# VectorE instead of GpSimd adds the kept residual to the FFN result

### What does this kernel compute?

```python
x = x + _layernorm(attn(_layernorm(x), ...))        # two branches of 8-token windows, LePE, proj, inner norm
x = x + _layernorm(ffn(_layernorm(x), ...))
# ffn: gate = silu(x @ w_gate * s_gate); up = x @ w_up * s_up; (gate * up) @ w_down * s_down
```

### What does the change do?

The four adds of `finish_add` (two steps of two) are issued by VectorE with the same waits, the same operands and the same signal. In the common list they stand where they stood, so on VectorE they come between the steps that it has before and after them: in STEADY after `pv_sum` a 0 and ahead of `pv_sum` a 1.

```diff
@@ block.gpsimd
-            def finish_add(t, u, bank):
-                pool.wait_ge(x1_done, t + 1)
-                for q in range(2 * u, 2 * u + 2):
-                    pool.wait_ge(y_norm, NQ * t + q + 1)
-                    nc.gpsimd.tensor_tensor(y[:, q, :], y[:, q, :], x1[:, q, :], ALU.add).then_inc(y_sum, 1)
-
...
-                        "finish_add": finish_add, "fuse_lo": fuse_lo})
+                        "fuse_lo": fuse_lo})
@@ block.vector
+            def finish_add(t, u, bank):
+                dve.wait_ge(x1_done, t + 1)
+                for q in range(2 * u, 2 * u + 2):
+                    dve.wait_ge(y_norm, NQ * t + q + 1)
+                    nc.vector.tensor_tensor(y[:, q, :], y[:, q, :], x1[:, q, :], ALU.add).then_inc(y_sum, 1)
+
...
-                       "scales": scales, "finish_last": finish_last, "finish_add_last": finish_add_last})
+                       "scales": scales, "finish_last": finish_last, "finish_add_last": finish_add_last,
+                       "finish_add": finish_add})
```

### What did one profiled run look like?

One profiled execution on the slowest core, in us unless ns is written; L12 is line 12 of the kernel. 1 busy time (PEld: TensorE's weight loads), 2 busy tenths in 40 slices (PEclk: granted clock), 3 DMA queues, 4 the chain that ended last, 5 costly groups with the idle time before them and its releaser, 6 DMA issues.

```text
span 1112.0 us, 13901 instructions
## 1 busy us (share of the span) xinstructions
PE 932.1 (84%) x4423; PEld 511.2 (46%) x4423; DVE 890.0 (80%) x1135; ACT 603.9 (54%) x907; POOL 697.9 (63%) x497
## 2 busy tenths in 40 slices
PE   5633538999889988999899988999899979889995
PEld 4432424555445544554445545454455543434442
DVE  4999997899798988899789988899889989642213
ACT  2546646655385646756475747655565635523422
POOL 2556555777479755876578756976487757632422
PEclk9856869999899999999999999999999999999997
DMA  6000310004002300023002400122002300230101
GB/s 163 22 17 3 97 37 16 16 23 115 1 1 76 95 20 0 22 73 94 0 0 75 113 0 0 48 81 59 1 1 76 77 0 1 76 76 1 38 1 38
DMA packets 78441, 45.93 MB, mean 41 GB/s; under 512 B 39616, under 2 KB 72384, under 8 KB 78400
## 3 DMA queue, kind: packets, MB, share of 16 engines
q1 hardware_dynamic: 73536, 45.10, 14.4%
q10 hardware_dynamic: 4864, 0.32, 0.3%
HBM read 28.63 MB, written 16.78 MB: 41 GB/s over the span
## 4 chain that ended last, share of the span: by engine, by line
PE 26%; DVE 26%; issue 17%; POOL 16%; ACT 13%; POOLq 0%; DVEq 0%; ACTq 0%
DVE prod L1088 10%; PE ps_gate L632 8%; PE ps_up L632 5%; PE ps_acc L656 4%; POOL sum L929 4%; PE ps_w L597 3%; POOL flo L982 3%; POOL xl L900 2%; DVE probs L1097 2%; ACT xb L736 2%; POOL o L977 2%; DVE attn L1097 2%; DVE xlo L1214 1%; POOL frs L885 1%; DVE fuse L1221 1%
## 5 line engine op out<-in xcount | busy, mean ns | idle before, releaser
L1088 DVE TENSOR_TENSOR prod<-ps_x,qkvl 128x2048 f32<-128x2048 f32 x128 | 290.5, 2282 | 8.2 <-ACT ps_x L761 7.7
L632 PE MATMUL ps_gate<-xhi,wg 128*128 128x512 f16 x512 | 198.7, 388 | 21.4 <-DVE xlo L1214 12.0
L982 POOL TENSOR_TENSOR flo<-fuse,fhi 128x512 f16<-128x512 f32 x128 | 148.9, 1166 | 92.4 <-ACT fhi L829 92.2
L632 PE MATMUL ps_up<-xhi,wu 128*128 128x512 f16 x512 | 196.3, 383 | 8.7 <-DVE fuse L1221 8.7
L632 PE MATMUL ps_gate<-xlo,wg 128*128 128x512 f16 x512 | 198.9, 388 | 0.0
L920 POOL TENSOR_TENSOR sum<-prod 128x1024 f32<-128x1024 f32 x64 | 150.7, 2361 | 75.6 <-DVE prod L1088 54.7
L632 PE MATMUL ps_up<-xlo,wu 128*128 128x512 f16 x512 | 195.7, 382 | 0.0
L929 POOL TENSOR_TENSOR sum<-prod 128x1024 f32<-128x1024 f32 x64 | 151.3, 2369 | 67.3 <-DVE prod L1088 66.2
L823 ACT ACTIVATE gact<-ps_gate,sgate 128x512 f32<-128x512 f32 x128 | 87.5, 684 | 157.3 <-PE ps_gate L632 156.9
L1221 DVE SCALAR_TENSOR_TENSOR fuse<-ps_up,sup,gact 128x512 f32<-128x512 f32 x128 | 95.4, 746 | 95.1 <-PE ps_up L632 78.8
L597 PE MATMUL ps_w<-wqkvl,xt 128*128 128x256 f32 x448 | 123.6, 401 | 24.2 <-ACT xt L743 16.5
(11 more groups left out here) (168 smaller groups left out, 1451.5 us busy)
## 6 DMA issues: line engine op xcount, KB each, us to landing
xb<-in_L_attn_x SPq DMA_DIRECT2D x64, 128.0 KB, 2.7
xr<-in_L_attn_x SPq DMA_DIRECT2D x16, 512.0 KB
attn_rows<-ratt SPq DMA_DIRECT2D x16, 512.0 KB, 3.7
o<-attn_rows SPq DMA_DIRECT2D x32, 256.0 KB, 4.2
out_x<-o SPq DMA_DIRECT2D x14, 512.0 KB
x<-in_L_ffn_w_gate SPq DMA_DIRECT2D x1, 1024.0 KB, 5.5
xr<-in_L_ffn_w_up SPq DMA_DIRECT2D x1, 1024.0 KB, 8.3
out_x<-o SPq DMA_DIRECT2D x4, 256.0 KB
```

Source lines behind the costliest of these rows:

```text
L632: mm = nc.tensor.matmul(ps[:], w[:, k, :], xs[:, k, :], start=(k == 0 and part == 0), stop=(k == KB - 1 and part == 1))
L982: nc.gpsimd.tensor_tensor(flo[:, m % SPLITS, :], fuse[:, m % 2, :], fhi[:, m % SPLITS, :], ALU.subtract).then_inc(flo_done, 1)
L1088: nc.vector.tensor_tensor(prod[:, half].rearrange("p (s j k) -> p s j k", j=WIN, k=WIN), left[:, :, None, :].broadcast_to([P, 4 * WIN, WIN ...
```

### What were the times without the change?

| what | value |
|---|---|
| time, median of 3 runs | 1118.66 us (1116.5 to 1118.77) |
| profiled execution | 1114.17 us, span 1112.0 us |
| PE busy | 932.1 us (84%) |
| VectorE (DVE) busy | 890.0 us (80%) |
| GpSimd (POOL) busy | 697.9 us (63%) |
| ScalarE (ACT) busy | 603.9 us (54%) |
| chain that ended last | PE 26%; DVE 26%; issue 17%; POOL 16%; ACT 13% |

### Faster or slower?

Slower: a run takes 1.3% more time than it did.

The kernel took 1132.95 us (1130.7 to 1135.83 in 4 runs) against 1118.72 us before. The ratio is 1.0133 with a 95% interval of 1.0106 to 1.0161, so it is slower, by some 14 us.

The account below looks back on a forecast made before the run. No engine was taken to bound alone: VectorE, TensorE and GpSimd run near full. Five steady tiles 1.3 us shorter in all and 0.8 us lost in the ending list's tile gave about -0.5 us on 1118.66, so 1118.2 us, range 1111 to 1126.

Parts of the forecast that it names:

- the price of the add on VectorE: On VectorE an add takes 0.69 us alone and four take 2.6 us, read from the last tile.
- the tile of the ending list: VectorE gets the adds in two pairs between full work, with 0.85 us of idle time; 0.8 us of loss taken.
- delay: In a steady tile, 0.3 to 0.5 us of the four adds' 2.6 us on VectorE is left over.
- gain from relieving GpSimd: Steady tile: 4.95 us leaves GpSimd, its two sums come earlier, TensorE's 0.86 us wait goes; net 0.25 us shorter.
- The idle time of VectorE beside the adds: In a steady tile VectorE idles 0.69, 0.84 and 0.58 us, 2.11 us together, which takes most of the adds.
- The chain of waits through GpSimd's adds: Steady tile: ScalarE idles 2.67 us for GpSimd's adds before keeping the next residual; TensorE then idles 0.86 us behind.
- The rival: VectorE's own order paces the tiles throughout: six times 2.6 us added, 1134 us; slower by over 0.2% had chance 0.30.

### Why was the prediction wrong?

**The main cause.** On VectorE the add has both inputs in SBUF, and beside a GpSimd instruction of this kernel that reads SBUF it doesn't run: one of the two engines stands until the other's instruction is over. In the steady tiles the four adds fell on GpSimd's halving sum and two low halves and took 5.00 us instead of 2.48, and the low halves 1.6 us instead of 1.16. With an instruction of one SBUF input and the same 0.68 us in place of each add, the four took 2.46 us and the kernel 1114.81 us, a ratio to the kernel before of 0.9992 (0.9978 to 1.0005), where the change itself had 1.0133 (1.0106 to 1.0161). With the adds on VectorE and GpSimd's low halves held back in five tiles until they were done, the four took 3.08 us and the kernel 1122.45 us, a ratio of 1.0059 (1.0038 to 1.0079). Over the six groups that were slowed, the waiting inside the adds comes to five times 2.5 us and once 2.4 us, some 15 us, which is the size of the loss. That it is the second SBUF input, and not the write of 512 values, is supported by the scaling of the FFN result on VectorE: the same instruction and shape, with one input in PSUM, stays at 676 to 684 ns over 28 executions, one group of them beside a low half. The Trainium skill states the rule (SBUF — State Buffer, "Who interferes with whom"): a VectorE instruction with two SBUF inputs contends with a GpSimd instruction that reads SBUF. The same section calls the shared pair of ports an exclusive lock, and says that the order of issue decides who blocks. The traces here agree, by the 5.00 and 2.46 us of the two groups, and by the first add, which stood for 0.73 us until a sum that had started before it was over.

**The step that failed is the price of the add on VectorE.** The prediction took 0.69 us for one and 2.6 us for four from the adds of the last tile, where GpSimd has next to nothing to do. A row of that kind prices an instruction alone. Seven groups of four moved. The last ran with GpSimd idle and took 2.48 us, and each of the other six cost about twice that: 5.00 us in the five steady tiles, and 1.47 and 3.44 us for the two pairs in the tile of the ending list.

With the right price the sum has the right sign and most of the size. Per steady tile it had 0.3 to 0.5 us of delay, left of the 2.6 us after 2.11 us of VectorE's idle time, and against it a gain from relieving GpSimd, which its net of 0.25 us shorter puts at 0.55 to 0.75 us. With 5.00 us in the place of 2.6 the delay is 2.9 us, and with that gain the tile is 2.1 to 2.3 us longer. The tiles measured 3.1 us longer (126.2 against 123.0). The 0.8 to 1.0 us between the two stays open; the 0.8 us that the two low halves lost may have a part in it. In the tile of the ending list the same price gave 0.8 us of loss, and 4.5 us were measured (120.45 against 115.96).

**The trace of the kernel before had the warning.** The softmax's subtraction on VectorE also has two SBUF inputs and the same 128x512 f32 shape, and it runs among GpSimd's work (min/median/max ns):

```profile
L1116 DVE TENSOR_TENSOR probs<-probs,smax x32: 692/1294/2346, 43.0 to 937.8; 128x512 f32<-128x512 f32 x32
```

Its shortest is the 0.69 us of the add alone, its median 1294 ns, and its longest 2346 ns. The attention's product of 2048 elements, which reads its left side from PSUM (`ps_x`), has no such spread: its 128 executions took 2.27 to 2.29 us before, with a mean of 2282 ns, and 2281 ns after. The median of the subtraction would have put the four adds at 5.2 us.

**The idle time of VectorE beside the adds was real.** The prediction let 0.69, 0.84 and 0.58 us of idle time between VectorE's next steps, 2.11 us together, take most of the work. That is borne out: four one-input instructions of 2.46 us together cost nothing measurable.

**The gain from relieving GpSimd is too small to be told.** The prediction saw GpSimd hold the thread while it adds and TensorE idle 0.86 us behind, and took a steady tile to be 0.25 us shorter on balance. With the adds left out on both engines the kernel took 1113.91 us, a ratio of 0.9988 (0.9973 to 1.0003), so all that relieving GpSimd can bring is within 0.27%, 3 us in seven tiles. The run with one-input instructions is what the prediction had in mind, four short instructions on VectorE and no adds on GpSimd; it forecast -0.5 us, or a ratio of 0.9996, and that run had 0.9992. The interval holds both this gain and none. The chain of waits through GpSimd's adds was there, but it was no price of any size to set against the new one.

**The rival had the direction, and not the mechanism.** The prediction's way to a slower time was that VectorE paces the tiles throughout and six times 2.6 us are added, 1134 us. The measured 1132.95 us came close to it by luck, since doubled adds less the idle time are about as much as single adds without it. As a mechanism it is refuted by the one-input run, which has that same 2.5 us of work per tile and no loss.

**TensorE's clock moved, but doesn't carry the loss.** In the profile after, TensorE was granted 0.57 of full speed from 475 to 479 us, a stretch behind the adds in which the kernel before had 1.00 (0.5 is the 1.2 GHz level). VectorE's lag on the run with one-input instructions grew from 1.03 us ahead of the adds (458.84 against 457.81) to 3.57 us right behind them (464.89 against 461.32), and it was still 3.55 us at a product of gate and up behind that stretch (481.22 against 477.67), so the lower clock added nothing there. Over whole executions one of the changed kernel with a mean granted clock of 0.941 took 1133.82 us, and one of the one-input kernel with 0.941 took 1115.73 us. A second dip, from 414 to 420 us at the start of a tile's FFN, was deeper after (0.50) than before (0.72), and the one-input kernel had 1.00 there. It may hold the 0.6 us by which a steady tile lost more than the 2.5 us of waiting in the adds; that was not tried by itself.

### What carries over to other kernels?

Before moving work between VectorE and GpSimd, count the SBUF inputs of the VectorE instruction and look at what GpSimd runs beside it. Price the instruction from a row of the same kind amid the same neighbours, and read the minimum, median and maximum of a form: a median of nearly twice the minimum, on one shape, was here waiting that is booked as work. If it must be moved, GpSimd's queued work can be held back behind it, as long as it has idle time to catch up in; here that took the ratio from 1.0133 to 1.0059. That GpSimd takes twice as long for an add (1.27 us against 0.69) is no reason to move it, since here the adds on GpSimd cost too little to be measured.

### What did the runs show of the hardware?

- The two engines took turns: with work queued on both, each of the first three adds waited for one GpSimd instruction (1.28, 1.64 and 1.64 us against 0.68) and each low half for one add (1.60 and 1.56 us against 1.16), rather than one engine finishing its queue first.
- Both engines wait, but not for the same time: a group of four adds lost 2.5 us, two low halves lost 0.8 us together (1.556 + 1.604 less twice 1.16).
- The statistics instruction, with one SBUF input, had 674 ns as its mean over 28, beside GpSimd or not. The scaling of the FFN result, with one input in PSUM and one in SBUF, had 676 to 684 ns.
